# Vision tower: scores ahead of the product with the values in TensorE's turn, and the first tile's statistics ahead of the column sums on VectorE

## The edit

In TensorE's list of functions `scores` leaves the first place (lag 3) and goes between `a_turn` and `heads_out` (lag 2). Before, `scores` of tile n followed `heads_out` of tile n - 1; now it precedes it. On VectorE the statistics of x tile 0 are taken ahead of the wait for the column sums, and left out of the pipeline's first turn; the helper functions only move up in the text so that this call can be made.

```diff
@@ VectorE @@
             for k in range(KX):
                 dve.tensor_scalar(tok_wc[:, k, :], tok_w[:, k, :], ln1_gb[:, 0, k:k + 1], None, ALU.mult
                                   ).then_inc(tok_weights, 1)
...
+            def later_x_stats(g, j):
+                if not isinstance(g, int) or g * G + j > 0:
+                    x_stats(g, j)
+
+            x_stats(0, 0)
             dve.wait_ge(tok_sums, 1)
             for k in range(KX):
                 dve.scalar_tensor_tensor(out=tok_wc[:, k, :], in0=ps[:, 0, 0:DIM], scalar=-1.0 / PIX,
...
             pipeline(dve, GROUPS, G, [(o_normed, 6), (less_max, 5), (tok_stats, 2), (h1_made, 6), (h0_made, 2),
-                                      (key_bias, 2), (dequantise, 2), (x_stats, 0)], peel=4)
+                                      (key_bias, 2), (dequantise, 2), (later_x_stats, 0)], peel=4)
@@ TensorE @@
-            pipeline(pe, GROUPS, G, [(scores, 3), (patches_out, 0), (o_turn, 4), (queries_keys, 2), (project, 4),
-                                     (p_turn, 3), (values, 2), (a_turn, 1), (heads_out, 3)])
+            pipeline(pe, GROUPS, G, [(patches_out, 0), (o_turn, 4), (queries_keys, 2), (project, 4),
+                                     (p_turn, 3), (values, 2), (a_turn, 1), (scores, 2), (heads_out, 3)])
```

More of the change, by code:

```diff
@@ L1034, in _ @@
                                   ).then_inc(tok_weights, 1)
[L1035 to L1046, removed]
             def moments(src, st, out, stats_done, ready, number):
@@ L1137, in dequantise @@
                                                  ).then_inc(dequantised, 1)
+            def later_x_stats(g, j):
+                if not isinstance(g, int) or g * G + j > 0:
+                    x_stats(g, j)
+            x_stats(0, 0)
+            dve.wait_ge(tok_sums, 1)
+            for k in range(KX):
+                dve.scalar_tensor_tensor(out=tok_wc[:, k, :], in0=ps[:, 0, 0:DIM], scalar=-1.0 / PIX,
+                                         in1=tok_wc[:, k, :], op0=ALU.mult, op1=ALU.add).then_inc(tok_weights, 1)
+            dve.wait_ge(rows_in, 16 * 4)
+            dve.wait_ge(tok_sums, 2)
+            dve.tensor_tensor(tok_b[:], tok_b[:], ps[:, 1, 0:DIM], ALU.add).then_inc(tok_weights, 1)
+            dve.wait_ge(tok_weights, 2 * KX + 1)
+            for j in range(G):
+                for i in range(2):
+                    dve.tensor_copy(vblk[:, j, i, :, :, HD], copy_parity[:].unsqueeze(1).to_broadcast([P, PAIRS, 2])
+                                    ).then_inc(consts_done, 1)
             pipeline(dve, GROUPS, G, [(o_normed, 6), (less_max, 5), (tok_stats, 2), (h1_made, 6), (h0_made, 2),
-                                      (key_bias, 2), (dequantise, 2), (x_stats, 0)], peel=4)
+                                      (key_bias, 2), (dequantise, 2), (later_x_stats, 0)], peel=4)
             dve.wait_ge(b_weights_in, 16 * 14)
```

## What the kernel has to compute

```python
def _L0_tok_ref(x, ln1_g, ln1_b, W, b, ln2_g, ln2_b):
    t = x.reshape(B, C, h, P, w, P)
    t = t.transpose(0, 2, 4, 3, 5, 1).reshape(B, h * w, P * P * C)
    t = _layernorm(t, ln1_g, ln1_b)
    t = jnp.einsum('bnp,dp->bnd', t, W) + b
    return _layernorm(t, ln2_g, ln2_b)

def _L0_attn_ref(x, qkv_w, qkv_b, proj_w, proj_b):
    qkv = x @ qkv_w + qkv_b
    qkv = qkv.reshape(b, n, 3, H, D)
    q, k, v = jnp.moveaxis(qkv, 2, 0)
    attn = jnp.einsum('bnhd,bmhd->bhnm', q, k) * scale
    attn = jax.nn.softmax(attn, axis=-1)
    out = jnp.einsum('bhnm,bmhd->bnhd', attn, v).reshape(b, n, c)
    return out @ proj_w + proj_b

h = _L0_tok_ref(x, ...)
h = h + _L0_attn_ref(_layernorm(h, axis=-1), ...)
...
```

## Where the time went without the edit

| | before |
|---|---|
| median of 3 runs | 1445.15 us (1444.08 to 1451.47) |
| the profiled execution | 1445.07 us |
| its span | 1443.3 us |
| PE busy (matmuls) | 1366.6 us, 95% |
| VectorE (DVE) busy | 765.6 us, 53% |
| ScalarE (ACT) busy | 632.5 us, 44% |
| GpSimd (POOL) busy | 677.1 us, 47% |
| granted TensorE clock | 0.98 of full speed |

### One profiled run, no edit

The page is one execution under the profiler, slowest core; times in us unless marked ns, Lnnn a source line. Parts: engine busy times, 40 slices in busy tenths (PEclk is TensorE's granted clock), DMA queues, the critical chain, the costliest instruction groups (busy, mean ns, idle before and its releaser), DMA issues. The chain is left out here.

```text
span 1443.3 us, 32728 instructions
## 1 busy us (share of the span) xinstructions
PE 1366.6 (95%) x11002; PEld 1195.1 (83%) x11002; DVE 765.6 (53%) x2184; ACT 632.5 (44%) x1311; POOL 677.1 (47%) x898
## 2 busy tenths in 40 slices
PE   7999999994999999999999999888999999999997
PEld 6888888883787888888888888767899999998996
DVE  6778777752246776555555554573233333333332
ACT  1664665562333333333333223311456556565563
POOL 5445444431433765444444454630265555555555
PEclk9999999996999999999999999999999999999999
DMA  8842222302400111111111111254265555555554
GB/s 317 279 129 83 99 98 94 113 15 99 175 16 15 69 61 55 63 58 55 55 55 59 63 55 56 88 190 157 54 112 96 102 95 101 97 99 92 98 100 65
DMA packets 93952, 136.55 MB, mean 95 GB/s; under 512 B 15361, under 2 KB 79489, under 8 KB 93057
## 3 DMA queue, kind: packets, MB, share of 16 engines
q1 hardware_dynamic: 62480, 93.12, 19.9%
q0 software_dynamic: 26736, 37.64, 14.6%
q10 hardware_dynamic: 4608, 4.20, 0.9%
HBM read 77.75 MB, written 57.16 MB: 93 GB/s over the span
## 5 line engine op out<-in xcount | busy, mean ns | idle before, releaser
L865 POOL DMA_INDIRECT out<-o_w,work x143 | 222.3, 1555 | 237.9 <-issue 171.8
L1679 PE MATMUL ps<-fc_w 128*128 128x128 f32 x2288 | 278.9, 275 | 0.3 <-ACT fc_w L998 0.3
L1679 PEld LDWEIGHTS ps<-fc_w 128*128 128x128 f32 x2288 | 266.8, 192 | 0.5 <-ACT fc_w L998 0.5
L1404 DVE TENSOR_TENSOR uv_w<-uv_w,ps 128x256 f32<-128x256 f32 x143 | 60.3, 421 | 256.9 <-ACT uv_w L1016 256.9
L1008 ACT ACTIVATE fc_w<-expert_gu 128x1024 f32 x143 | 151.2, 1057 | 38.7 <-issue 38.7
L843 POOL DMA_INDIRECT rows_dram<-work,to_rows x128 | 127.8, 999 | 51.2 <-issue 51.2
L1696 PE MATMUL ps<-expert_d,uv_w 128*128 x572 | 147.2, 380 | 0.2 <-DVE uv_w L1404 0.2
L1561 PE MATMUL ps<-work,sh_gu 128*128 128x256 f32 x512 | 120.3, 396 | 9.0 <-DVE work L1229 8.8
L776 POOL TENSOR_TENSOR b_var<-b_mv,eps_col 128x2 f32<-128x2 f32 x48 | 9.7, 202 | 246.2 <-DVE b_mv L1152 245.9
L1561 PEld LDWEIGHTS ps<-work,sh_gu 128*128 128x128 f32 x512 | 100.8, 199 | 24.6 <-issue 10.2
L1561 PE MATMUL ps<-expert_d,fc_w 128*128 128x256 f32 x512 | 116.4, 386 | 2.3 <-ACT expert_d L948 2.3
(11 more groups left out here) (208 smaller groups left out, 2563.2 us busy)
## 6 DMA issues: line engine op xcount, KB each, us to landing
work<-rows_dram SPq DMA_DIRECT2D x143, 144.0 KB, 2.5
expert_gu<-in_x SPq DMA_DIRECT2D x32, 384.0 KB, 3.7
expert_gu<-in_xT SPq DMA_DIRECT2D x32, 384.0 KB, 3.1
out<-work SPq DMA_DIRECT2D x64, 128.0 KB, 2.4
h_dram<-work ACTq DMA_DIRECT2D x32, 128.0 KB, 1.7
work<-h_dram SPq DMA_DIRECT2D x32, 128.0 KB, 2.8
work<-out SPq DMA_DIRECT2D x32, 128.0 KB, 2.7
expert_d<-in_expert_d SPq DMA_DIRECT2D x1, 4096.0 KB, 16.7
```

Source lines behind the costliest of these rows:

```text
L865: pool.indirect_dma_start(out, bass.IndirectOffsetOnAxis(ap=xg[:, j % XG, ID:ID + 1].bitcast(I32), axis=0), y[:, j % G, :], None, compute_ ...
L1404: dve.tensor_tensor(hT[:, j % G].rearrange("p k t -> p (k t)"), act_g[:, j % G, :], ps[:, b, FE:2 * FE], ALU.mult).then_inc(d_read["gu"], 1)
L1679: ins = pe.matmul(ps[:, b, c * P:(c + 1) * P], w_now[:, j % 2, k, c * P:(c + 1) * P], xgT[:, j % G, k, :], start=(k == 0), stop=(k == KD - 1))
```

## Forecast, written ahead of the run

The prediction took TensorE to bound the steady turn, with a loop through VectorE and ScalarE almost as long. Base 1445, plus 10 for full turns, plus 1 for the drain, minus 1 at the start, gave 1455 us, range 1446 to 1461.

## Measured

The kernel now needs 0.68% more time.

The changed kernel takes 1457.12 us (median of 6 runs, 1456.32 to 1459.08), the kernel before 1447.33 us on the same chips (6 runs, 1444.08 to 1451.47). The ratio is 1.0068, with a 95% interval from 1.0054 to 1.0081: slower by 9.8 us. The profiled execution has a span of 1455.6 us, against 1443.3 us.

A forecast was written before the change was run, and what follows sets the result against it.

The forecast's parts named there:

- TensorE bounds the turn, and a loop through the other engines is almost as long: Steady first stage: TensorE's weight loads nearly back to back, 9.61 us a turn; loop runs from values' product through VectorE, ScalarE.
- VectorE's unchanged order makes the earlier scores worthless: Steady turn: VectorE still waits first for the product with the values, which ends about 0.5 us later; earlier scores bring nothing.
- About 0.35 us should show as a wait at the values' product: Each steady turn: of ScalarE's 0.5 us slip, about 0.35 us remains, as its queries' and keys' read was partly TensorE-held.
- Some 28 full turns and 1 us more while the pipeline drains: First stage: the wait per turn over some 28 full turns costs 10 us, the draining turns 1 us more.
- The start comes 1.1 us earlier: Start: statistics (1.3 us) fit VectorE's 2.60 us column-sum wait if tile 0 is there; first turn about 1.1 us earlier, once.
- The sum: Whole kernel: 1445 + 10 + 1 - 1 = 1455 us; chance of slower by over 0.5% 0.67.

## Review

### Why the prediction was right on the time and wrong on the place

**Main cause.** TensorE's product with the values now runs behind the scores and ends 0.62 us later in the turn, and VectorE waits for that product before it takes the scores, though they are there. So the maxima, the exponentials and ScalarE's read for the projection, which stands behind them in order, slip by 0.56 us against TensorE. The projection had 0.21 us of slack; the remaining 0.35 us became a wait of TensorE in every turn, 9.60 to 9.96 us. With the move alone, and VectorE's early statistics left out, the kernel took 1457.56 us. With the move kept and VectorE taking the scores first, the turn was back at 9.60 us and the kernel took 1449.02 us against 1446.86 us before.

**TensorE bounds the turn, and a loop through the other engines is almost as long.** Right. A move that adds no TensorE work lengthened the turn, and by less than the 0.56 us slip.

**VectorE's unchanged order makes the earlier scores worthless.** Right. VectorE's wait for the product with the values grew from 0.41 to 1.03 us, and turning those two functions round on VectorE took the cost of the steady turns away.

**About 0.35 us should show as a wait at the values' product.** The number came true, the place was wrong, and this is the step that failed. The loop was followed one function too far: the prediction went through all of ScalarE's reads to that of queries and keys and its reader, the values' product, and passed over the read for the projection, which comes first in the same chain and which TensorE needs earlier. Its slack of 0.21 us was in the timeline of the kernel before (read ended at 155.14, projection at 155.47). In the changed kernel the gap ahead of the values' product is 0.17 us, as it was, and the new 0.28 us gap stands ahead of the projection. With ScalarE's read for the projection put ahead of the exponentials, the turn fell to 9.72 us, and only 0.12 us appeared at the values' product, with the reads of queries and keys 0.14 us earlier than in the changed kernel.

That the number came out at 0.35 us is luck. At the values' product it was mis-sized too: the slip was 0.56 us, not 0.5, and the read of the keys stood 0.25 us behind ScalarE's own order, not 0.1 (0.75 us after the read of the queries before, 0.50 us once ScalarE's order held it). The keys' read so ended 0.32 us later against TensorE, and the product had about 0.08 us of slack behind it: alone, its wait would have been about 0.24 us, an estimate from these rows. It stayed hidden behind the longer wait of the projection, which comes earlier in the turn.

A rival was a cost of the move in TensorE itself. The Trainium skill, TensorEngine Tiling (Array Packing), section Key Properties, says that changing the tiling mode, not just the tile, drains TensorE. A turn of either order has five changes of tile shape; four of them show a gap of 0.17 us in the weight loads, and the fifth, behind the product with the values, 0.05 us. Whether these gaps are such a drain no run here shows, but the move adds none, and with VectorE's functions turned round the moved order ran at 9.60 us.

**Some 28 full turns and 1 us more while the pipeline drains.** Nearly right. It was 25 steady turns, 8.7 us with the few around them, and 1.7 us in the drain.

**The start comes 1.1 us earlier.** Missed. The statistics of the first tile fitted into the wait for the column sums, but those of the next tile then waited for their own load (0.59 us, and 1.18 us with the early statistics alone), so the first turned tile came only 0.23 us earlier, and in the profiled execution the stretch behind it ran at a lower granted clock. The fourth tile began 0.59 us later than before. With the early statistics alone the kernel took 1445.62 us, 0.1% under the kernel before; the trace does not show where that would come from.

**The sum.** 1455 us was forecast on a base of 1445, so 10 us were forecast and 9.8 us measured (1457.12 against 1447.33, ratio 1.0068). The parts add up less well than the whole: the trace has 8.7 us in the turns and 1.7 us in the drain, 10.4 us where 11 were forecast, and no gain at the start where 1 us was. That these nearly cancel is luck as well.

### What to carry to other kernels

Where engines run in order, moving a producer earlier helps only if its consumer asks for it earlier too: here VectorE asked for the other product first, and so only the loss of that one's place was felt. Before such a move, list every product that TensorE takes back from the engine whose work slips, in TensorE's order, and read each one's slack from the timeline; the one that falls short by most takes the wait, and shorter waits behind it are hidden until it is mended. Turn the consumers' orders together with the producer's, and look at the drain as well, where nothing covers the new order. The Trainium skill, Perfetto Trace Analysis, section Optimization Strategy, advises to find the gaps on the bounding engine and what ends them; here the gap that mattered, 0.28 us, was marked only as issue, and the source had to name its releaser.

### What the runs showed of the hardware that was not expected

From 23 to 32 us, behind a wait of TensorE's matmuls of 4.6 us in the kernel before and 4.0 us in the kernel after, the mean granted clock was 0.81 in the kernel before and 0.74 in the kernel after, between the levels of 1.2 and 2.4 GHz (0.5 and 1), and one patches' product took 4.14 and 4.82 us of weight loads there, against 2.46 us in a steady turn. It was 0.81 with the early statistics alone and with the scores moved alone, again 0.74 with both and VectorE's two functions turned round as well, and 0.85 with both and ScalarE's read for the projection put first. So neither half of the change sets it by itself; what does was not tried.
